# The first two and the last three images of a two-layer mixture and attention kernel, scheduled anew

## What was changed

- Tail: iteration 7 has mixture a of image 7 and softmax of image 6, and no mixture c any more. Iteration 8 has mixture c of image 5 beside the maxima of image 7, then softmax 7. Iteration 9 has mixture c of images 6 and 7 in one list of 16 groups. Iteration 10 is gone.
- Head: image 0's transposes and statistics come first; its exp, routing, gates and bias go into the slots of mixture a. GpSimd sets only what the group norm and the first routing need, and the other constants follow the prologue. The high parts of the expert weights are made by ScalarE, the low ones by VectorE; the parts are spread over more slots, and the ones and 256 in vaug and ks are written with each cleared piece.
- Image 1 is prepared during mixture a of image 0, on xch and xcl as its operands in place of xah and xal. Image 1's maxima begin at slot 27 in place of 32, and image 2's logits and routing go into the softmax.

The diff, cut: left out are changes of signature alone (`iteration(it, attend)`, `moes(it)`, `rounds(it)` without flags), and the new semaphores.

```diff
@@ -80,18 +80,8 @@
-    for it in range(FIRST_LOOP):
-        iteration(it, True, it >= 1, it >= 2)
-    for it in range(FIRST_LOOP, NIMG):
-        iteration(it, True, True, True)
-    iteration(NIMG, False, True, False)
-    iteration(NIMG + 1, False, False, True)
-    iteration(NIMG + 2, False, False, True)
-def image_c(it):
-    return Image(it, -3 if isinstance(it, int) and it > NIMG else -2)
+    for it in range(NIMG + 2):
+        iteration(it, 1 <= it <= NIMG)
...
@@ -165,60 +155,65 @@
 ROUTE_C = [(38, "route_c", 0), (40, "route_c", 1), (42, "route_c", 2), (45, "route_c", 3), (48, "gates_c", 0)]
-ROUTE_C_LATE = [(0, "route_c", 0), (0, "route_c", 1), (1, "route_c", 2), (1, "route_c", 3), (4, "gates_c", 0),
-                (5, "bias_c", 0), (6, "bias_c", 1)]
 GN = [(39, "x_turn", 0), (42, "x_turn", 1), (54, "gn_stats", 0), (56, "gn_mean", 0), (61, "gn_spread", 0)]
...
               (10, "gates_a", 0), (20, "bias_a", 0), (22, "bias_a", 1), *FRONT)
+FRONT_LATE = [(3, "ln1_apply", 0), (4, "ln1_apply", 1), (6, "x1_turn", 0), (8, "x1_turn", 1), (10, "qk", 0),
+              (11, "qk", 1), (13, "qk", 2), (15, "qk", 3)]
+SOFT_LATE = placed((0, "gn_apply", 0), (2, "logits_a", 0), (4, "exp_a", 0), (4, "route_a", 0), (5, "route_a", 1),
+                   (6, "route_a", 2), (12, "gates_a", 0),
+                   (20, "bias_a", 0), (22, "bias_a", 1), *FRONT_LATE)
 MAX_A = 56
...
     if isinstance(it, int) and it == 0:
-        first = [(0, "split_w2", 0), (1, "route_a", 0, 0), (1, "route_a", 1, 0), (1, "route_a", 2, 0),
-                 (2, "split_w1", 1), (3, "gates_a", 0, 0), (4, "bias_a", 0, 0), (5, "bias_a", 1, 0),
-                 (6, "split_w2", 1), (7, "x_load", 0)]
-        first += [(8 + 2 * n, ("split_w1", "split_w2")[n % 2], 2 + n // 2) for n in range(2 * W1_PARTS - 4)]
-        first += [(25 + n, "turn_watt", n) for n in range(3)] + [(29 + n, "turn_wp", n) for n in range(2)]
-        first += [(32 + 2 * n, "zero", n) for n in range(ZEROS)]
-        return placed(*first, *GN), placed((0, "gn_apply", 0)), placed()
+        first = [(0, "exp_a", 0, 0), (0, "route_a", 0, 0), (0, "route_a", 1, 0), (1, "route_a", 2, 0), (2, "split_w2", 0),
+                 (4, "split_w1", 1), (5, "gates_a", 0, 0), (6, "bias_a", 0, 0), (7, "bias_a", 1, 0), (8, "split_w2", 1),
+                 (9, "x_load", 0), (10, "split_w1", 2), (12, "split_w2", 2)]
+        first += [(15 + 3 * n, ("split_w1", "split_w2")[n % 2], 3 + n // 2) for n in range(2 * W1_PARTS - 6)]
+        first += [(34, "turn_watt", 0), (37, "turn_watt", 1), (41, "turn_watt", 2), (44, "turn_wp", 0),
+                  (46, "turn_wp", 1)]
+        first += [(33 + 4 * n, "zero", n) for n in range(ZEROS)]
+        return (placed(*first, (39, "x_turn", 0), (43, "x_turn", 1), (51, "gn_stats", 0), (54, "gn_mean", 0),
+                       (57, "gn_spread", 0), (60, "gn_apply", 0), (63, "logits_a", 0)),
+                placed((0, "ln1", 0, 0), (0, "ln1", 1, 0), (1, "route_a", 0), (1, "route_a", 1)), placed())
     if isinstance(it, int) and it == 1:
-        first = [(0, "logits_a", 0, 0), (0, "exp_a", 0, 0), (1, "route_a", 0, 0), (1, "route_a", 1, 0),
-                 (2, "route_a", 2, 0), (4, "gates_a", 0, 0), (5, "bias_a", 0, 0), (6, "bias_a", 1, 0),
-                 (7, "ln1", 0, -1), (8, "ln1", 1, -1), (8, "x_load", 0), (11, "ln1_apply", 0, -1),
-                 (12, "ln1_apply", 1, -1)]
-        first += [(14 + 2 * n, "x1_turn", n, -1) for n in range(NC)] + [(18 + 2 * n, "qk", n, -1) for n in range(2 * NC)]
-        return (placed(*first, (26, "val", 0), (28, "val", 1), (29, "keep_x1", 0),
-                       *maxima_at(32, SLOTS_A - 1, 0, MAXU), *GN),
-                placed(*GN_LATE, (3, "maxima", 0)), SOFT)
-    if isinstance(it, int) and it == NIMG:
-        return (placed(*VALUES, (16, "sum_inverse", 0), (34, "normalise_y", 0), (35, "normalise_y", 1),
-                       (37, "project", 0), (40, "project", 1), (41, "keep_x1", 0),
-                       *maxima_at(3, SLOTS_A - 1, 0, MAXU)),
-                placed((0, "maxima", 0)),
-                placed((0, "ln2", 0), (1, "ln2", 1), (4, "ln2_apply", 0), (5, "ln2_apply", 1), (6, "x2_turn", 0),
-                       (8, "x2_turn", 1), (11, "logits_c", 0), (12, "exp_c", 0), (13, "route_c", 0),
-                       (14, "route_c", 1), (15, "route_c", 2), (16, "route_c", 3), (21, "gates_c", 0)))
-    if isinstance(it, int) and it == NIMG + 1:
+        first = [(1, "exp_a", 0, 0), (2, "route_a", 2, 0), (4, "ln1_apply", 0, -1), (5, "ln1_apply", 1, -1),
+                 (6, "gates_a", 0, 0), (7, "bias_a", 0, 0), (8, "bias_a", 1, 0), (9, "x_load", 0),
+                 (10, "x1_turn", 0, -1), (12, "x1_turn", 1, -1)]
+        first += [(14 + 2 * n, "qk", n, -1) for n in range(2 * NC)]
+        return (placed(*first, (22, "val", 0), (24, "val", 1), (25, "keep_x1", 0),
+                       *maxima_at(27, SLOTS_A - 1, 0, MAXU), *GN),
+                placed((0, "maxima", 0), (1, "ln1", 0), (1, "ln1", 1)), SOFT_LATE)
+    if it == NIMG - 1:
+        return (placed(*VALUES, *TO_X2, *KEEP, *TO_C, *ROUTE_C, *maxima_at(3, SLOTS_A - 1, 0, MAXU)),
+                placed((0, "maxima", 0), (1, "ln1", 0), (1, "ln1", 1)), placed(*FRONT_LATE))
+    if it == NIMG:
         return (placed(),
-                placed((1, "bias_c", 0, -3), (4, "bias_c", 1, -3), (5, "sum_inverse", 0), (14, "normalise_y", 0),
-                       (15, "normalise_y", 1), (16, "project", 0), (18, "project", 1), (19, "ln2", 0),
-                       (20, "ln2", 1), (25, "ln2_apply", 0), (26, "ln2_apply", 1), (28, "x2_turn", 0),
-                       (30, "x2_turn", 1)),
-                placed((0, "store", 0, -3)))
-    if isinstance(it, int) and it == NIMG + 2:
+                placed((0, "val", 0), (1, "bias_c", 0, -3), (3, "val", 1), (6, "bias_c", 1, -3), (7, "sum_inverse", 0),
+                       (14, "normalise_y", 0), (15, "normalise_y", 1), (17, "project", 0), (19, "project", 1),
+                       (20, "keep_x1", 0), *maxima_at(2, 33, 0, MAXU), (33, "maxima", 0)),
+                placed((0, "ln2", 0), (1, "ln2", 1), (2, "store", 0, -3), (4, "ln2_apply", 0), (5, "ln2_apply", 1),
+                       (7, "x2_turn", 0), (9, "x2_turn", 1), (11, "logits_c", 0), (12, "exp_c", 0), (13, "route_c", 0),
+                       (14, "route_c", 1), (15, "route_c", 2), (16, "route_c", 3), (20, "gates_c", 0)))
+    if it == NIMG + 1:
         return (placed(),
-                placed((0, "logits_c", 0, -3), (0, "exp_c", 0, -3),
-                       *((slot, name, unit, -3) for slot, name, unit in ROUTE_C_LATE)),
-                placed((0, "store", 0, -3)))
+                placed((0, "bias_c", 0, -3), (2, "bias_c", 1, -3), (4, "sum_inverse", 0), (13, "normalise_y", 0),
+                       (14, "normalise_y", 1), (16, "project", 0), (18, "project", 1), (19, "ln2", 0), (20, "ln2", 1),
+                       (23, "ln2_apply", 0), (24, "ln2_apply", 1), (26, "x2_turn", 0), (28, "x2_turn", 1),
+                       (30, "logits_c", 0), (31, "exp_c", 0), (32, "route_c", 0), (33, "route_c", 1),
+                       (34, "route_c", 2), (38, "route_c", 3), (38, "store", 0, -3), (39, "gates_c", 0),
+                       (40, "bias_c", 0), (42, "bias_c", 1)),
+                placed((0, "store", 0)))
     beside_c = [(1, "bias_c", 0), (5, "ln1", 0), (6, "bias_c", 1), (6, "ln1", 1), (10, "ln1_apply", 0),
...
@@ -226,8 +221,8 @@
-PROLOGUE = ["split_gate", "x_turn", "x_turn", "gn_stats", "gn_mean", "gn_spread", "split_w1", "gn_apply", "logits_a",
-            "exp_a"]
+PROLOGUE = [("x_turn", 0), ("x_turn", 1), ("gn_stats", 0), ("gn_mean", 0), ("gn_spread", 0), ("split_gate", 0),
+            ("split_w1", 0), ("gn_apply", 0), ("logits_a", 0)]
...
@@ -237,22 +232,36 @@
-Group = namedtuple("Group", "moe c e")
-def rounds(moe_a, moe_c):
-    groups = [Group(0, c, e) for c in range(NC) for e in range(EA)] * moe_a
-    groups += [Group(1, c, e) for c in range(NC) for e in range(EC)] * moe_c
-    if not moe_a:
+Group = namedtuple("Group", "moe c e b")
+def groups_of(it):
+    def dense(b, cs):
+        return [Group(1, c, e, b) for c in cs for e in range(EC)]
+    first = [Group(0, c, e, it) for c in range(NC) for e in range(EA)] if it < NIMG else []
+    if it == NIMG + 1:
+        return first, dense(NIMG - 2, range(NC)) + dense(NIMG - 1, range(NC))
+    if it == NIMG:
+        return first, dense(NIMG - 3, range(NC))
+    return first, dense(it - 2, range(NC)) if 2 <= it < NIMG - 1 else []
+def rounds(it):
+    first, second = groups_of(it)
+    groups = first + second
+    if not first:
         yield None, None, 0, range(SLOTS_A)
-    for n, (up, down) in enumerate(zip(groups + [None], [None] + groups) if groups else ()):
-        phase, g = (0, n) if moe_a and n < GA + (not moe_c) else (1, n - GA * moe_a)
-        yield up, down, phase, range(TC * g, TC * (g + 1))
-    if not moe_c:
```

(142 more changed lines are left out.)

11 lines of the change are left out of this document (4 added, 7 removed).

## The program it belongs to

```python
x = x + _L0_conv_ref(_gn(x), ...)     # "a": 8 experts 96 -> 384 -> 96, gelu, the gates of the top 2, dense
t = _to_tokens(x)
t = t + _L1_attn_ref(_ln_t(t), ...)   # causal attention, 6 heads of 16, 1024 tokens, a projection
t = t + _L1_ffn_ref(_ln_t(t), ...)    # "c": 4 experts 96 -> 384 -> 96, gelu, the gates of the top 2, dense

def _L0_conv_ref(x, Wg, bg, W1, b1, W2, b2):
    logits = jnp.einsum('bhwd,de->bhwe', x, Wg) + bg
    ...
    gates = jax.nn.softmax(sparse_logits, axis=-1)
    h = jnp.einsum('bhwd,edf->bhwef', x, W1) + b1
    h = jax.nn.gelu(h, approximate=False)
    y = jnp.einsum('bhwef,efo->bhweo', h, W2) + b2
    out = jnp.einsum('bhweo,bhwe->bhwo', y, gates)
```

## The kernel as it stood

| | before |
|---|---|
| median of 3 runs | 1399.39 us (1399.3 to 1401.2) |
| profiled execution, its own time | 1401.64 us |
| its span in the trace | 1399.8 us |
| PE busy | 1254.4 us (90%) |
| ACT busy | 983.0 us (70%) |
| DVE busy | 824.3 us (59%) |
| POOL busy | 796.7 us (57%) |
| mean granted TensorE clock | 0.952 of full |

### One profiled run, no edit

How to read it: one execution, slowest core, us unless ns; L and a number is a source line. 1 busy time by engine, 2 the same in 40 slices (tenths; PEclk the granted TensorE clock), 3 DMA queues, 4 the chain that set the end, 5 groups by cost and what they waited for, 6 DMA issues and landing times.

```text
span 1399.8 us, 32907 instructions
## 1 busy us (share of the span) xinstructions
PE 1254.4 (90%) x12573; PEld 726.5 (52%) x12573; DVE 824.3 (59%) x2526; ACT 983.0 (70%) x2008; POOL 796.7 (57%) x815
## 2 busy tenths in 40 slices
PE   3797896999999999999999999999999999998868
PEld 1464553366644665366645665366644665342445
DVE  4865386178834787178834787178834774383342
ACT  2575755867787778877787778867787778606666
POOL 4675553277835676277835676276835676102556
PEclk9887998999999999999999999999999999958988
DMA  5000300310013000310013000310003000210100
GB/s 119 12 2 13 58 1 2 66 28 2 2 29 77 2 2 14 69 25 2 2 31 75 2 2 14 69 25 2 2 28 67 2 2 14 57 24 2 25 12 13
DMA packets 38159, 34.77 MB, mean 25 GB/s; under 512 B 26859, under 2 KB 28780, under 8 KB 38002
## 3 DMA queue, kind: packets, MB, share of 16 engines
q1 hardware_dynamic: 21362, 26.37, 8.9%
q10 hardware_dynamic: 16640, 6.29, 1.7%
HBM read 22.62 MB, written 9.63 MB: 23 GB/s over the span
## 4 chain that ended last, share of the span: by engine, by line
PE 56%; DVE 18%; ACT 8%; issue 7%; POOL 4%; SPq 2%; DMA 2%; POOLq 2%; DVEq 1%; ACTq 0%
PE ps_y L658 21%; PE ps_u L658 18%; PE ps_r L658 9%; PE ps_m L658 7%; DVE mpart L1184 4%; POOL hidl L637 3%; DVE acc L1133 3%; ACT hidh L952 3%; ACT xn L966 2%; DVE yt L1312 2%; ACT hid L951 1%; POOLq L617 1%; SPq L529 1%; PE ps_m L677 1%; SPq L513 1%
## 5 line engine op out<-in xcount | busy, mean ns | idle before, releaser
L637 POOL TENSOR_TENSOR hidl<-hid,hidh 128x512 f16<-128x512 f32 x576 | 679.5, 1195 | 267.7 <-ACT hidh L952 259.5
L951 ACT ACTIVATE hid<-ps_u 128x512 f32<-128x512 f32 x576 | 343.7, 597 | 264.2 <-PE ps_u L658 250.0
L658 PEld LDWEIGHTS ps_y<-w2s,hidh 128*128 128x128 f16 x4608 | 277.0, 98 | 152.3 <-issue 15.0
L952 ACT ACTIVATE hidh<-ps_u 128x512 f16<-128x512 f32 x576 | 341.7, 593 | 0.0
L1184 DVE TENSOR_REDUCE mpart<-ps_r 128x1 f32<-128x512 f32 (+2 forms) x576 | 296.6, 548 | 73.6 <-PE ps_r L658 64.5
L658 PE MATMUL ps_y<-w2s,hidh 128*128 128x96 f16 x4608 | 324.1, 207 | 7.8 <-DVE acc L1133 7.8
L599 POOL TENSOR_SCALAR_AFFINE_SELECT probs<-probs 128x384 f32<-128x384 f32 x128 | 66.5, 521 | 296.2 <-ACT probs L991 296.1
L658 PE MATMUL ps_y<-w2s,hidl 128*128 128x96 f16 x2304 | 226.7, 208 | 4.8 <-POOL hidl L637 4.0
L658 PE MATMUL ps_r<-ks,qs 96*128 96x512 f16 (+2 forms) x576 | 193.8, 351 | 16.3 <-DVE mpart L1184 8.1
L658 PE MATMUL ps_u<-xah,w1h 97*128 97x512 f16 x408 | 161.8, 397 | 34.8 <-ACT hidh L952 29.8
L991 ACT ACTIVATE probs<-ps_r 128x512 f32<-128x512 f32 (+3 forms) x352 | 152.7, 510 | 29.2 <-PE ps_r L658 29.1
(11 more groups left out here) (185 smaller groups left out, 1462.1 us busy)
## 6 DMA issues: line engine op xcount, KB each, us to landing
rb<-rsum_dram SPq DMA_DIRECT2D x24, 256.0 KB, 4.2
qs<-qk_dram SPq DMA_DIRECT2D x48, 96.0 KB, 3.0
ks<-qk_dram SPq DMA_DIRECT2D x48, 96.0 KB, 3.9
xin<-in_x_dram ACTq DMA_DIRECT2D x8, 384.0 KB, 3.7
qk_dram<-qk_h SPq DMA_DIRECT2D x16, 192.0 KB, 2.1
qk_dram<-qk_l SPq DMA_DIRECT2D x16, 192.0 KB, 2.3
out_dram<-xo ACTq DMA_DIRECT2D x8, 384.0 KB, 2.9
w_raw<-in_L_conv_W_dram SPq DMA_DIRECT2D x8, 288.0 KB, 4.4
```

Of the source, the lines that this page charges most:

```text
L637: g.tensor_tensor(hidl[:, grp.k % HB, j, :], hid[:, j, :], hidh[:, grp.k % HB, j, :], ALU.subtract).then_inc(hl_ready, 1)
L658: return nc.tensor.matmul(dst, lhsT, rhs, start=start, stop=stop, skip_group_check=True)
L951: a.activation(hid[:, j, :], bank[:], ACT.Gelu, scale=1.0 / WS)
L952: a.activation(hidh[:, grp.k % HB, j, :], bank[:], ACT.Gelu, scale=1.0 / WS).then_inc(h_ready, 1)
```

## On the chip

Run time went down by 2.6%.

The kernel went from a median of 1399.35 us (four runs, 1394.5 to 1401.2) to 1361.91 us (four runs, 1360.14 to 1363.17). The ratio is 0.9735, with a 95% interval of 0.9717 to 0.9753. The profiled execution took 1360.14 us by its own time and spans 1358.2 us in the trace, 41.6 us less than the span before. Two executions further down, one of the kernel before (1770.84 us at a granted clock of 0.652) and one of the kernel with image 1 on the first operand pair (2017.72 us at 0.559), are slow runs and are left out of the medians.

What follows compares the result with a forecast made beforehand. TensorE and the vector engines together were taken to bound the kernel, with the pipeline broken at both ends. Gains 12 + 16 + 10 + 24 + 2 = 64 us, less about 4, gave 1339 us, range 1317 to 1364.

Steps and rivals of the forecast that it cites:

- The start, 10 us forecast: Head: first triple of first-layer matmuls at 24 us instead of 33.91, with statistics ahead of constants and routing behind the first group.
- Mixture a of image 0, 24 us forecast: Head: way to image 1's groups falls from 93 to about 69 us by halved weight splitting, spread zeroing, early image 1.
- the 69: Head: expected us from the first triple of first-layer matmuls to image 1's groups, 57 us of it groups.
- Image 1, 2 us forecast: Head: image 1's maxima spread over five slots more give perhaps 2 us beside later work in softmax.
- Mixture c of image 5 beside the maxima, 12 us forecast: Tail: eight groups move from ahead of softmax 6 into the last image's maxima; net 12 us gained.
- 36 - 6 - 8 = 22 forecast: Tail: groups took about 36 us; their 16 maxima cost about 6 elsewhere, open drain and stacking before softmax about 8.
- 47 to 57 forecast: Tail: last image's maxima stretch grows from 47 to 57 us; VectorE carries 39.5 us of maxima and about 16 of combining.
- 4 us for new waits: Whole kernel: about 4 us taken off the 64 us of summed gains.
- Joining the last two mixtures, 16 us forecast: Last stretch: images 6 and 7 run without a gap, 78 us against 94, 16 us gained.
- the 21: Last stretch: about 21 us for transposes, projections and the drain, added to 57 us of groups.

## Looking back

### Why the prediction was right in direction and range, and where it missed

**The outcome.** The forecast was 1339 us, in a range of 1317 to 1364; the kernel took 1361.91 us, near the upper edge. 60 us of gain were forecast and 37 measured (41.6 in the two traces).

**The main cause** is that TensorE is starved less at the two ends. From 60 to 80 us it was busy 14.29 us at a granted clock of 0.74 and is busy 19.18 us at 1.00; beside the last image's maxima the clock was 0.50 to 0.51 and is 1.00. The middle of the trace took 787.1 us before and 787.4 after. Two thirds of the gain are the head: with the last three images scheduled as before and the head changed, the kernel took 1373.29 us against 1400.3. The rest is the tail, and there it is mixture c of image 5 beside the maxima of image 7.

Of the head's 28.0 us, the largest part is where image 0's routing, weight splitting and clearing stand beside its mixture: with these alone back in their old slots, the kernel took 1375.06 us, and the softmax of image 0 ended 12.4 us later, at 260.5 us instead of 248.1. With both parts of the weights on VectorE it ended 7.3 us later (kernel 1368.1 us), with image 1 in its old slots 3.1 us later, and with image 1 on the first operand pair 1.7 us later. Four traces whose heads are the same put this mark from 246.6 to 249.4 us, so each of these figures is uncertain by 1.5 us and the last is not told apart from nothing. The earlier start with constants set later was not undone alone. The 3.5 us that the four leave of the 28.0 do not measure it, since parts undone one at a time need not add up: with the old slots, VectorE waited 3.72 us ahead of the routing for a high part of w2 from ScalarE, a wait that the kernel before did not have.

**The start, 10 us forecast, 5.3 measured.** The forecast took the row at 33.91 us for the first matmuls of image 0's mixture, and set 24 us in its place. The row is a later triple: the first such matmul was at 21.5 us and is at 17.3, and the first gelu was at 24.1 us and is at 18.8. With both parts of the weights on VectorE it is at 21.1, so 2.3 us of the 5.3 need ScalarE's help.

**Mixture a of image 0, 24 us forecast, 14.8 measured.** The forecast set 93 us, from a row at 33.91 to one at 126.74, against 69. The length was right by chance, since both ends were misread: it goes from 24.1 to image 1's first matmul at 117.23. The step that failed is the 69, 57 us of groups and 12 for all else: it took 78.3 us. The starts of the gelus of its 48 hidden tiles say where (us; the last column is the pace of undisturbed groups, 3.48 us for three tiles, in a kernel with image 7's chain left out of the end):

| from, to | before | after | at 3.48 us a group |
|---|---|---|---|
| 1st to 12th tile | 20.1 | 21.5 | 12.8 |
| 12th to 42nd tile | 51.6 | 39.1 | 34.8 |
| 42nd tile to image 1's first matmul | 21.5 | 17.7 | 8.1 |

The spreading and the division of the weights did what was hoped in the middle: 4.3 us are left above the pace. There the chain of work that ended last lies on GpSimd from 38.99 to 60.36 us, and ScalarE, which got the high parts beside its own 6 gelus of 0.6 us in each group, is busy 19.23 of 20 us. With the low parts of the weights zeroed, VectorE down to 9.56 of 20 us and GpSimd's pieces back at 1.16 us, the middle took 38.2 us.

What the 69 us had no room for are the two ends of the mixture, 18 us above the pace together. At the start the exp of image 0's routing, which stood ahead of the mixture before, brings two table loads of 1.28 us on ScalarE between the first two tiles, and two bias matmuls take 1.62 and 1.39 us. At the end the last six tiles wait for image 1's statistics on VectorE, among which stand three fills of two rows of ks, 1.76 us each: from 80 to 90 us VectorE is busy 8.56 of 10 us, TensorE 6.63 at a clock of 0.86 and ScalarE 3.65. The last row stays at 17.7 to 18.0 us in four other traces with the same mixture, and in the one with the high parts on VectorE. The second operand pair is what took them down from 21.5 us, the figure before and again with image 1 on the first pair. What the fills, the bias and the table loads are worth was not run by itself.

**Image 1, 2 us forecast, 7.9 measured** from its first matmul to the end of its predecessor's softmax (158.9 to 151.0 us). The forecast counted five slots by which the maxima begin sooner. The maxima end 12.4 us sooner, and the softmax, which now carries the norm, logits and routing of image 2, gives 4.5 back. With the old slots for image 1 alone, this stretch took 155.7 us, against 150.9 to 152.5 in four traces with the new ones, so the slots are worth 3 to 5 us of the 7.9. The rest was not taken apart.

**Mixture c of image 5 beside the maxima, 12 us forecast, 12.3 measured, and 4.2 given back behind it.** The iteration without that mixture became 21.5 us shorter (36 - 6 - 8 = 22 forecast). The stretch of the maxima grew from 46.6 to 55.8 us (47 to 57 forecast), on VectorE, busy 16.88 and 17.46 of 20 us there. The forecast had no term for the softmax behind it, which went from 42.5 to 46.7 us (43.2 with the old tail, 45.3 to 46.7 in all eight traces with the new one). That its 4 us for new waits, which it placed nowhere, come to the same is luck, and what makes this softmax longer is open.

**Joining the last two mixtures, 16 us forecast, 5.8 in the traces.** This was the largest miss. The forecast took a row at 1364.87 us for the start of image 7's groups, which began at 1352.57; and it added 57 us of groups and 21 for all else to 78 us. The stretch took 87.3 us. The step that failed is the 21: at 3.48 us a group 55.7 us are groups, and 31.6 all else. With the two mixtures taken apart again, the stretch took 88.8 us and the kernel 1363.52, so the joining itself is worth 1.5 us by this pair of traces. Traces of the same slots differ by more: 88.8 to 93.1 us in three with the mixtures apart, 87.1 to 90.8 in six with them joined. It is a few microseconds at most, and may be none.

The sum took image 7's serial chain (sums to memory and back, division, projection, norm, transposes, logits, routing, gates) as work to be packed beside the groups. It is a chain of waits that all engines meet in the order of their slots: TensorE stood 2.85 us for the divided sums, 2.57 and 1.77 for gelu behind the norm and behind exp, and 3.51 for the gates, 10.7 us together, and about 10 us are the chain's own matmuls. The granted clock was 0.73 and 0.83 in the 20 us behind the first of these waits, and 0.83 from 1320 to 1330 us, at the last. With the chain left out, the same 16 groups ran one every 3.48 us at full clock, and the stretch took 64.3 us. The kernel before had the same waits, 4.1 us for the divided sums and 3.5 for the gates. Joining moved the boundary and not the waits.

One of these waits, the 1.77 us, has a known part. ScalarE loads a table before exp and one before the next gelu, 1.28 us each in the trace (at 1313.61 and 1315.24 us), and the next gelu starts 2.95 us after the last one ended. The Trainium skill, "ScalarE: Activation LUTs", section "What ACT_TABLE_LOAD costs", gives 1283 ns for a load, and the trace agrees. It adds about 1380 ns of draining to each switch; here the load starts 0.02 us after the gelu before it ends, and two loads and the exp between them fill the 2.95 us, so this trace does not show the draining.

### What to carry to other kernels

At the ends of a pipelined kernel, count the serial chain that the last item must go through, wait by wait, and compare it with the independent work that can stand beside it: moving eight groups beside 72 maxima gained what the sum said, joining two lists of groups around an unbroken chain gained 1.5 us, less than the same slots vary by. Where engines walk one list of slots, the places of small chores are worth as much as their lengths: the same splitting, routing and clearing cost 12.4 us more when packed. When work goes from one engine to another, take the receiver's load in that stretch, and not its mean over the span (ScalarE 73% on the page, 96% from 40 to 60 us). And before a row of the chain is taken as the start of a stage, look at the tile itself: the view of the chain lists only the longest pieces, and three such rows here were 12.4, 9.5 and 12.3 us late.

### What the runs showed of the hardware that was not expected

- A piece of GpSimd that takes 1.16 us took up to 1.87 us while VectorE computed low parts of weights from two inputs in SBUF. With VectorE's part replaced by a fill, 17 pieces lay between 1.156 and 1.164 us. The Trainium skill, "SBUF — State Buffer", section "Who interferes with whom", has VectorE instructions with two SBUF inputs contend with GpSimd's reads, and the trace agrees. It was on the chain that ended last and still worth little: 30 hidden tiles took 38.2 us without it and 39.1 with it.
- VectorE's fill of 2 partitions x 6144 float16 took 5.18 us, and three fills of 2 x 2048 took 1.76 us each. One of 98 partitions x 1024 four-byte words, which are 2048 float16, took 0.91 us. All three come to 0.84 to 0.89 ns for each element of one partition, so the few partitions bring nothing, and writing two float16 as one word halved the time.
- A part of the kernel that was not changed took 8.8 us more in one trace (image 1 in its old slots), 4.8 of them in a stretch in which the granted clock fell to 0.57 for ten microseconds and stayed at 1.00 in the other trace. So a difference of a few microseconds between medians is not yet the price of the part that was edited; here the marks inside the traces decided, and they too are worth only as much as they agree between traces of the same slots.
